# One value matmul of 96 rows in place of a 64-row and a 96-row one, in the two-unit groups of a sparse attention

**Profile.** The page is one execution under the profiler, slowest core; times in us unless marked ns, Lnnn a source line. Parts: engine busy times, 40 slices in busy tenths (PEclk is TensorE's granted clock), DMA queues, the critical chain, the costliest instruction groups (busy, mean ns, idle before and its releaser), DMA issues.

```text
span 477.1 us, 9218 instructions
## 1 busy us (share of the span) xinstructions
PE 441.9 (93%) x2901; PEld 364.5 (76%) x2901; DVE 334.4 (70%) x1174; ACT 237.7 (50%) x829; POOL 226.9 (48%) x296
## 2 busy tenths in 40 slices
PE   4899999999999999999998588989999999898994
PEld 2555899998999989998886455555557768798994
DVE  4864769785476676889765657767658707999877
ACT  2533344875363655666420435544545522894663
POOL 1532324253322345454556704455556636865692
PEclk9999999999999999999999979999999999999998
DMA  7980000000000000800786524454435245000002
GB/s 268 368 177 0 2 0 1 3 0 1 0 2 14 0 1 23 319 25 24 291 354 236 214 76 125 136 143 133 116 108 146 79 181 216 1 2 1 1 14 78
DMA packets 20530, 46.29 MB, mean 97 GB/s; under 512 B 3713, under 2 KB 14497, under 8 KB 19201
## 3 DMA queue, kind: packets, MB, share of 16 engines
q1 hardware_dynamic: 16064, 34.43, 21.7%
q0 software_dynamic: 3840, 10.62, 6.1%
q10 hardware_dynamic: 576, 0.64, 0.5%
HBM read 31.72 MB, written 13.96 MB: 96 GB/s over the span
## 4 chain that ended last, share of the span: by engine, by line
PE 78%; DVE 9%; POOL 4%; issue 3%; DMA 2%; ACT 1%; SPq 0%; DVEq 0%; ACTq 0%; POOLq 0%
PE ps L534 11%; PE ps L628 10%; PE ps L706 9%; PE ps L551 7%; PE ps L651 6%; PE ps L899 5%; PE ps L791 5%; PE ps L909 3%; PE ps L794 3%; PE ps L539 2%; DMA W<-in_wA 2%; PE ps L867 2%; POOL rs L1144 2%; POOL h_rows L1195 2%; PE ps L818 1%
## 5 line engine op out<-in xcount | busy, mean ns | idle before, releaser
L1201 POOL DMA_INDIRECT y_rows<-sq,tki x48 | 46.9, 977 | 54.2 <-ACT sq L1079 49.0
L1144 POOL TENSOR_TENSOR sm<-sm,mh 128x7 f32<-128x7 f32 (+4 forms) x30 | 37.1, 1242 | 53.8 <-DVE sm L1357 33.7
L1144 POOL TENSOR_TENSOR rs<-ve,mh 128x1 f32<-128x1 f32 (+1 forms) x58 | 35.7, 616 | 53.5 <-DVE ve L1351 28.9
L628 PE MATMUL ps<-xT,W 128*128 128x224 f32 x256 | 53.5, 354 | 0.0
L1181 POOL TENSOR_TENSOR W<-W,sm 128x384 f32<-128x384 f32 (+2 forms) x40 | 32.3, 814 | 44.3 <-DVE sm L1561 43.4
L628 PEld LDWEIGHTS ps<-xT,W 128*128 128x128 f32 x256 | 46.5, 190 | 0.4
L1195 POOL DMA_INDIRECT h_rows<-HX,row_i x32 | 32.4, 1012 | 19.0 <-DVE HX L1354 9.2
L971 ACT ACTIVATE sq<-ps 128x128 f32<-128x128 f32 x112 | 29.2, 274 | 21.9 <-PE ps L534 21.8
L980 ACT ACTIVATE W<-W,sm 128x64 f32<-128x64 f32 (+4 forms) x112 | 36.5, 400 | 6.1 <-DVE W L1550 3.7
L534 PE MATMUL ps<-cs,W 128*128 128x128 f32 (+1 forms) x232 | 34.3, 274 | 1.2 <-DVE W L1796 1.2
L551 PE MATMUL ps<-W,xT 128*128 128x512 f32 (+1 forms) x96 | 31.9, 485 | 1.7 <-ACT xT L929 1.7
(11 more groups left out here) (319 smaller groups left out, 1277.4 us busy)
## 6 DMA issues: line engine op xcount, KB each, us to landing
W<-in_wex SPq DMA_DIRECT2D x2, 2304.0 KB
W<-y_rows SPq DMA_DIRECT2D x8, 512.0 KB, 6.6
W<-in_wex SPq DMA_DIRECT2D x2, 1920.0 KB
oT<-h_rows SPq DMA_DIRECT2D x48, 66.0 KB
W<-in_wex SPq DMA_DIRECT2D x2, 1152.0 KB
h_rows<-W SPq DMA_DIRECT2D x1, 2112.0 KB, 13.2
W<-in_wA SPq DMA_DIRECT2D x1, 2048.0 KB, 12.5
wo_s<-in_woT SPq DMA_DIRECT2D x1, 2048.0 KB, 17.1
```

The source lines that it names most:

```text
L628: ii = e.matmul(ps[bank_of[step]][:, u * 256:u * 256 + 224], lhsT=wq_s[:, kt, (2 * i + u) * 128:(2 * i + u) * 128 + 128], rhs=xT[:, kt, b ...
L1144: return e.tensor_tensor(dst, src, m[0:dst.shape[0]], ALU.pow)
L1201: e.indirect_dma_start(yd, bass.IndirectOffsetOnAxis(ap=tki[:, j:j + 1], axis=0), yb[j % NY], None).then_inc(S(f"d_y{j % NY}"), 16)
```

**Starting point.**

| what | before |
|---|---|
| device time, median of 3 runs | 472.15 us (471.9 to 472.85) |
| profiled execution: span, first to last instruction | 477.1 us |
| profiled execution: time beside the span | none given, the page has the span alone |
| TensorE busy | 441.9 us, 93% of the span, 2901 instructions |
| weight loads | 364.5 us, 76% |
| VectorE, ScalarE, GpSimd busy | 334.4, 237.7, 226.9 us |
| granted TensorE clock, mean | 0.989 |

**Computes.**

```python
k = rms(k, g_k_norm)                      # keys and values in chunks of S = 32, HKV = 4 key heads, HD = 128
scores = where(pos >= chunk_ends, qr . lmk / sqrt(RD), -inf)   # a token against the chunks that ended before it
_, idx = top_k(scores, min(8, C)); idx = sort(idx)             # C = 256 / 32 = 8 chunks
rw = softmax(sel)                                              # a weight for each chunk
p = softmax(att.reshape(B, L, HKV, G, topk, S), axis=-1)       # a softmax inside each chunk
p = p * rw[:, :, None, None, :, None]
out = einsum('blhgks,blhksd->blhgd', p, sv)                    # the value product
```

**Change tried.** In the groups of two units the chunk 7 now stands first in `pr` (columns 0 to 223) and the chunk 6 behind it (224 to 415). The columns 416 to 447 of every slot of `pr` are set to zero once at the start and never written again. The fourth transpose takes the last 64 columns of chunk 6 and these 32 zeros, so that slot 2 of the bank has 96 filled rows as slot 3 has, and one matmul of 96 rows and 256 columns serves both. The slots keep their places, so `turn` and `o` are as before. The weights `rwG` are laid out in the new order, and two waits count one more memset.

```diff
--- before.py
+++ after.py
@@ -379,7 +379,7 @@
                 groups += [(b, [(v, 4, 4), (v, 5, 5), (v, 3, 3)], 0) for v in range(4)]
                 groups += [(b, [(v, 1, 2), (v + 1, 1, 2), (v, 2, 2), (v + 1, 2, 2)], 12) for v in (0, 2)]
             for b in bs:
-                groups += [(b, [(v, 6, 6), (v, 7, 7)], 20) for v in range(4)]
+                groups += [(b, [(v, 7, 7), (v, 6, 6)], 20) for v in range(4)]
         NU = len(groups)
 
         def group(u):
@@ -394,6 +394,8 @@
         def turned(u):
 
             us = groups[u][1]
+            if len(us) == 2:
+                return [(1, 0, 0, 128), (0, 1, 0, 128), (3, 0, 128, 224), (2, 1, 128, 224)]
             first = [(i, i, 0, 96 if n == 3 else 128) for i, (v, c, n) in enumerate(us)]
             return first + [(len(us) + k, i, 128, 256 if us[i][2] == 5 else 32 * us[i][2]) for k, i in enumerate(i for i, (v, c, n) in enumerate(us) if n > 4)]
 
@@ -659,7 +661,7 @@
                     else:
                         pe.wait_ge(S("kT"), 8)
                         pe.wait_ge(S("r_act"), R["qrT"])
-                        pe.wait_ge(S("lay"), 3)
+                        pe.wait_ge(S("lay"), 4)
                     for slot, i, lo, hi in turned(u):
                         v, c, n, at = un[i]
                         ii = tr(ps[2 + u % 2][0:hi - lo, slot * 128:slot * 128 + 128], pr[:, u % RU, at + lo:at + hi])
@@ -683,8 +685,7 @@
                         ii = e.matmul(ps[4][:, 256:384], lhsT=V0[0:96, vc], rhs=pp[0:96, 256:384], start=True, stop=True)
                     elif len(un) == 2:
                         e.matmul(ps[4][:, 0:256], lhsT=V0[:, vc], rhs=pp[:, 0:256], start=True, stop=False)
-                        e.matmul(ps[4][:, 0:128], lhsT=V1[0:64, vc], rhs=pp[0:64, 256:384], start=False, stop=False)
-                        ii = e.matmul(ps[4][:, 128:256], lhsT=V1[0:96, vc], rhs=pp[0:96, 384:512], start=False, stop=True)
+                        ii = e.matmul(ps[4][:, 0:256], lhsT=V1[0:96, vc], rhs=pp[0:96, 256:512], start=False, stop=True)
                     else:
                         for i in range(2):
                             to, of = (x.rearrange("p (c v m) -> p c v m", c=2, v=2)[:, :, i, :] for x in (ps[4][:, :], PT4[u % 2]))
@@ -992,7 +993,7 @@
                         e.activation(PT[:, u % 2, 0:384], turns[:, 0:384], ACT.Copy)
                         a = e.activation(PT1[u % 2][0:32], turns[0:32, 384:512], ACT.Copy)
                     else:
-                        ac.wait_ge(S("lay"), 3)
+                        ac.wait_ge(S("lay"), 4)
                         a = e.activation(PT4[u % 2][0:64], turns[0:64, :], ACT.Copy)
                     a.then_inc(S("pt"), 1)
                 elif name == "o":
@@ -1356,7 +1357,7 @@
             def mean_eps(src, scale):
                 return e.tensor_scalar(src, src, scale, EPS, ALU.mult, ALU.add)
 
-            for x in (pr[:, 4, 256:320], PT4[0][64:128], PT4[1][64:128]):
+            for x in (pr[:, 4, 256:320], pr[:, :, 416:448], PT4[0][64:128], PT4[1][64:128]):
                 e.memset(x, 0.0).then_inc(S("lay"), 1)
             for x in (upto_f, upto_s):
                 zero = v.mark(e.memset(x[:, 0:1], 0.0))
@@ -1497,7 +1498,7 @@
                     v.wait_ge(v.own, spr)
                 elif name == "r_rep":
                     v.wait_ge(S("r_pe"), R["rep"])
-                    for c, n, at in ((4, 4, 0), (5, 5, 4), (3, 3, 9), (1, 2, 12), (1, 2, 14), (2, 2, 16), (2, 2, 18), (6, 6, 20), (7, 7, 26)):
+                    for c, n, at in ((4, 4, 0), (5, 5, 4), (3, 3, 9), (1, 2, 12), (1, 2, 14), (2, 2, 16), (2, 2, 18), (7, 7, 20), (6, 6, 27)):
                         i = e.tensor_copy(rwG[:, :, at:at + n], rep_ps[:, c % 4, c // 4::2, 0:n])
                     i.then_inc(S("rwG"), 1)
                 elif name == "s_bias":
```

**Estimate beforehand.** TensorE was taken to bound the attention, busy 151.36 of 151.40 us. 15 groups at 0.41 us give 6.15 us, scaled to 6.1, the other edits zero: 472.15 - 6.1 = 466.1 us, range 464.5 to 469.4 us (8 in 10).

**Outcome.** The edit saved 1.1% of the run time.

The changed kernel takes 466.57 us (median of 4 runs, 466.23 to 468.84); the kernel before took 472.1 us beside it (4 runs, 471.9 to 472.85). The ratio is 0.989, with a 95% interval of 0.9868 to 0.9913, so the change saves 5.5 us; by the interval 4.1 to 6.2 us. Forecast were 6.1 us and a time of 466.1 us. The profiled execution of the kernel after took 466.23 us, with a span of 463.7 us, so 2.5 us lie outside its span.

The account below looks back on a forecast made before the run.

Parts of the forecast that it names:

- The value product: In each two-unit group the new 96-row, 256-column matmul takes 0.43 us, so the product falls from 1.27 to 0.86 us.
- Fifteen groups: Of 16 two-unit groups, 15 count up to GpSimd's row writes, at 0.41 us each, 6.15 us in all.
- step of scaling by 472.15 / 477.1: The 6.15 us from the profile's 477.1 us span, scaled to the unprofiled median of 472.15 us, became 6.1 us.
- The edits at zero: Unit order, wider fourth transpose, zero-column memset and raised waits cost zero; the transposes at most 1.8 us over 16 groups.
- B: Rival: the new matmul's weight loads are not hidden, 0.63 us instead of 0.43, 3.2 us gained, 469.0 us; chance 0.10.
- C: Rival: a two-unit group's 512 columns alone set its time, 0 us gained, 472.1 us; chance 0.05.
- D: Rival: scores-to-weighing chain sets the pace in two dense four-group stretches; 2.9 us gained, 469.3 us; chance 0.08.
- F: Rival: clock at 0.50 before the experts returns later; slower by 0.94 us needs 14 us more there; chance 0.03.
- A: The forecast case for the whole kernel, 466.1 us, with its own range from 464.6 to 467.6 us; chance 0.74.
- the wide one: The range for 8 in 10 for the whole kernel's time, from 464.5 to 469.4 us.

Follow-up runs that it names:

- e1: The changed kernel with its 96-row, 256-column matmul cut into two of 96 rows and 128 columns; 466.37 us, ratio 0.9902 to the kernel before.
- e2: The changed kernel with the old value product (64-row, then 96-row matmul) and all its other edits kept; 472.51 us, ratio 1.0007 to the kernel before.
- e4: The changed kernel with the 96-row matmul of the three-unit groups cut into 64 and 32 rows; 479.19 us, ratio 1.0134 to the kernel before.
- e6: The kernel before with its 96-row matmul put ahead of the 64-row one in the two-unit groups; 471.32 us (one run).
- e5: The kernel before, unchanged, profiled a second time; 472.07 us (one run), span 470.3 us.
- e3: The changed kernel with the new product in only the first eight of sixteen two-unit groups, the old one in the others; 469.6 us, ratio 0.9931 to before.
- e7: The changed kernel, with no further edit, profiled a second time; 467.91 us (one run), span 465.7 us.

**Why the prediction was right.**

*The value product.* I chose 0.43 us for the new matmul, from the three-unit group, over 0.84 us, from today's 96-row matmul. The chain after has 0.43; the group gives 1.27 - 0.87 = 0.40 us where I had 0.41, by rounding. The reason, that a 64-row matmul costs on the way in and on the way out, was an argument from the earlier trace rows. It is now shown from three sides: without 64 rows three matmuls cost almost the same as two (e1, 0.2 us in all), with them the loss is back (e2), and bringing 64 and 32 rows into a group that had none creates the loss there (e4). It follows the neighbour and not the matmul: the same 96-row matmul takes 0.42 us behind 64 rows and 0.22 behind 96 or 128 (e1, e6). One thing in my reading of the earlier trace rows does not hold: the idle time of the loads is not the size of the loss. Each change costs 0.20 us in the chain, while the loads idled for 0.33 us on the way in and 0.12 on the way out; that these two add up to 0.45, near the 0.40 lost, is chance, and the forecast rests on the chain instead. The Trainium skill has a rule that fits, in "TensorEngine Tiling (Array Packing)", Key Properties: a change of the tiling mode, not merely of the tile, drains TensorE. Its modes have 128, 64 and 32 rows (the same page, Available Configurations). The traces agree as far as the row count goes: a change among these three costs some 0.2 us (e2, e4), and one from 128 to 96 rows nothing (0.22 us, e1 and e6). That a change of mode is what happens inside the engine is not shown.

*Fifteen groups.* 15 x 0.40 = 6.0 us at the row writes; 6.01 and 6.00 us were seen, counted from the first product. The timed runs gave 5.5 us (4.1 to 6.2 by the interval) and 5.9 us (e1, the same gain), which 6.0 us fits. My step of scaling by 472.15 / 477.1 had no ground, since the 7 us that the profiled execution had too many lie behind the attention; it changed the sum by 0.06 us.

*The edits at zero.* Order of the units, transposes, memset and raised waits: e2 puts them together at 0.00 us between the first product and the row writes, and at a ratio of 1.0007 over the whole.

*B, the 96-row loads stand bare:* 0.8 us over 16 groups were seen, 0.05 each, where B needs 0.2 each, and nothing in the chain. The sentence of the Trainium skill ("TensorE: Matmul & The Clock Gate", Part 3, What overlaps and what doesn't) that a weight load overlaps a running matmul only when it goes to other row groups does not hold here: L688's loads begin 0.05 us after the matmul on the same rows has begun, and going to other rows does not help in e4, where the 32-row loads wait for the 64-row matmul (1.9 us over 16 groups). *C, the columns alone:* the same 512 columns take 1.27 us (e2) and 0.87 us (e1). *D, handed back:* TensorE idles for 0.04 us in 145.40. *F, the clock:* the place at 0.50 lies elsewhere in each execution, of the same kernel too: at 276 us in the earlier trace rows and 264.6 us in e5, at 256.0 and 256.7 us in the two profiles of the kernel after, 6.8 and 10.2 us long. In e2 the clock is 1.00 from 250 to 300 us; e2, e3 and e7 have 3.4 us at the lower level behind the experts instead or besides. So no run shows that the change moves this place, and the price that I gave was wrong where I gave it: the first place of e7, 3.4 us longer, cost some 0.3 us and not 1.7, because a wait for the experts' rows took up the rest. The 1.7 us that e7 did lose came behind the experts, a place that I had not thought of. The 467.91 us of e7 lie beyond A's own range, which ends at 467.6, and inside the wide one only because that one holds B and D. Why the clock falls behind the experts in some executions stays open; no experiment was made on it.

*Misses of the experiments:* e4's size, for want of a price for the third change, and e6's idle times. In both the count of changes of the row count was the right thing to count, and the idle time of the loads was not.

**What to carry to other kernels.**

Where matmuls of 64 or 32 rows stand between full ones, count the changes of the row count, about 0.2 us each here, and see whether zero rows can take the small matmul up to the 96 or 128 rows of its neighbours: 128 columns cost 0.22 us on 96 rows as on 128. Whether a 64-row matmul between others of 64 rows would be cheaper than that was not measured. Read the price from the chain of waits, by the same columns with another neighbour; the idle time of the weight loads shows the place but not the size. When a saving is 1%, compare a way inside the trace, from a place just ahead of the change to one just behind it, before trusting the span: here it gave 149.46 us in all three profiles with the old product (before, e5 and e2), whose spans are 470.3 to 477.1 us.

**What the runs showed of the hardware.**

A change of the row count costs about 0.2 us when a matmul of 128 columns follows (0.42 in place of 0.22), whether from 128 to 64 (e2, e4), 96 to 64 (e6), 64 to 96 (e2) or 64 to 32 (e4), 0.19 us when it falls on scores (1.75 against 1.56 in e6), and 0.14 to 0.15 us when it falls on transposes (0.91 against 0.77 in e6, 0.59 against 0.44 in e4). The transposes' loads are shorter (143 ns on the mean against 191); that this makes the difference is not shown. The columns of the stationary operand are free of this: four transposes take the same 0.44 us with one of 64 columns of it and one of 96 as with two of 96 (the kernel after). And the granted clock fell to 0.50 at 379.6 us in e7 though TensorE had been busy for all of the 4.5 us before (the row below), and in the same way at 385.3 us in e2 and at 384.8 us in e3; in the kernel after it kept 1.00 at that place.

```profile
375.00:379.50 4.50, 4.50 (x22) 2.44 (x21) 0.00 (x0) 0.00 (x0) 0.00 (x0) 1.00 0.66 238
```
